# Scaled sum of the second ternary layer moved from DVE to ACT and Pool, with a new order of Pool's work

## The diff under test

The scaled sum of the second layer is split. ACT scales the integers out of PSUM into a new SBUF tile y2 (hidden_scaled, signal s_y2s), and Pool adds y2 to xs (residual, signal s_x1). PE, which reuses p_tok, waits for s_y2s in place of s_x1 there. The product of the token's scale and the weight's mean, a DVE instruction in scales, is applied by ACT: in the copy of the broadcast scales of the first layer, and in a one-column activation ahead of hidden_round for the second. Pool's list is reordered: rstd of the second adapter stands after the first send block of an iteration, the residuals of sequence i-3 after the second send block and after the third, and residual_and_bias acts on sequence i-3 at the iteration's end where it acted on i-4 after the first send block.

```diff
--- before.py
+++ after.py
@@ -119,6 +119,7 @@
         cb = [sb(f"cb{n}", [P, 2, S]) for n in range(2)]
         sbuf_s = [sb(f"act{n}", [P, FC, S]) for n in range(2)]
         q2 = sb("q2", [P, 4, TB])
+        y2 = sb("y2", [P, TB, D])
         zb = sb("zb", [P, TB, F])
         q2T = sb("q2T", [P, FC, S], BF16)
 
@@ -226,7 +227,7 @@
         s_zaT = sem("s_zaT"); s_qT = sem("s_qT"); s_rbT = sem("s_rbT"); s_deq = sem("s_deq")
         s_h = sem("s_h"); s_g = sem("s_g"); s_c0 = sem("s_c0"); s_tap = sem("s_tap"); s_diag = sem("s_diag"); s_conv = sem("s_conv"); s_silu = sem("s_silu")
         s_sT = sem("s_sT"); s_q2 = sem("s_q2"); s_zb = sem("s_zb"); s_zbT = sem("s_zbT")
-        s_q2T = sem("s_q2T"); s_y2 = sem("s_y2"); s_x1 = sem("s_x1")
+        s_q2T = sem("s_q2T"); s_y2 = sem("s_y2"); s_y2s = sem("s_y2s"); s_q2w = sem("s_q2w"); s_x1 = sem("s_x1")
         s_x1b = sem("s_x1b"); s_x1T = sem("s_x1T"); s_x1Te = sem("s_x1Te"); s_zk = sem("s_zk")
         s_zr = sem("s_zr"); s_yk = sem("s_yk"); s_mvc = sem("s_mvc"); s_rsc = sem("s_rsc")
         s_xf = sem("s_xf"); s_xfT = sem("s_xfT"); s_xfTe = sem("s_xfTe"); s_rows = sem("s_rows")
@@ -494,6 +495,11 @@
                     ins = pool.tensor_tensor(x1b[:, j, :], xs[:, TB * b + j, :], bup[b % 2][:], op=ALU.add)
                 ins.then_inc(s_x1b, 1)
 
+            def residual(b, j):
+                t = TB * b + j
+                pool.wait_ge(s_y2s, t + 1)
+                pool.tensor_tensor(xs[:, t, :], xs[:, t, :], y2[:, j, :], op=ALU.add).then_inc(s_x1, 1)
+
             def send(h, k):
 
                 lo, hi = tiles_of(h)
@@ -511,18 +517,21 @@
             for i in range(NB + 2):
                 run_group(send, i - 6, 0)
                 run_group(send, i - 7, 3)
-                run(residual_and_bias, i - 4)
+                run(rstd, i - 4, mv_c, rstd_c, s_mvc, s_rsc)
                 run_group(send, i - 6, 1)
                 run_group(send, i - 7, 4)
-                run(rstd, i - 4, mv_c, rstd_c, s_mvc, s_rsc)
+                run(rstd, i, mv_a, rstd_a, s_mva, s_rsa)
+                run(residual, i - 3, 0)
                 run_group(send, i - 6, 2)
                 run_group(send, i - 7, 5)
-                run(rstd, i, mv_a, rstd_a, s_mva, s_rsa)
+                run(residual, i - 3, 1)
+                run(residual_and_bias, i - 3)
             send(1, 0)
-            residual_and_bias(NB - 2)
             send(1, 1)
             rstd(NB - 2, mv_c, rstd_c, s_mvc, s_rsc)
+            residual(NB - 1, 0)
             send(1, 2)
+            residual(NB - 1, 1)
             residual_and_bias(NB - 1)
             send(1, 3)
             rstd(NB - 1, mv_c, rstd_c, s_mvc, s_rsc)
@@ -587,7 +596,7 @@
                 pe.wait_ge(s_qT, b + 1)
                 pe.wait_ge(s_q1, b + 1)
                 for j in range(TB):
-                    ins = pe.transpose(p_ad(b)[:, j * P:(j + 1) * P], q1[:, 2, j:j + 1].to_broadcast([P, P]), ident[:])
+                    ins = pe.transpose(p_ad(b)[:, j * P:(j + 1) * P], q1[:, 3, j:j + 1].to_broadcast([P, P]), ident[:])
                 ins.then_inc(s_rbT, 1)
 
             def up_pair(b, p):
@@ -620,7 +629,7 @@
                 if b == 0:
                     pe.wait_ge(s_wscale, 2)
                 if b:
-                    pe.wait_ge(s_x1, TB * (b - 1) + j + 1)
+                    pe.wait_ge(s_y2s, TB * (b - 1) + j + 1)
                 if j == 0:
                     if p_tok_use["places"]:
                         pe.wait_ge(s_dest, p_tok_use["places"])
@@ -697,7 +706,7 @@
                 pe.wait_ge(s_mask, h + 1)
                 if h < EARLY_GROUPS:
                     out_ = p_tok
-                    pe.wait_ge(s_x1, TB * p_tok_use["sequence"] + 1)
+                    pe.wait_ge(s_y2s, TB * p_tok_use["sequence"] + 1)
                     p_tok_use["places"] = h + 1
                 else:
                     out_ = p_a
@@ -805,7 +814,7 @@
                 pe.wait_ge(s_table, 1)
                 experts(0)
                 pe.wait_ge(s_dest, EARLY_GROUPS)
-                pe.wait_ge(s_x1, TB * NB)
+                pe.wait_ge(s_y2s, TB * NB)
                 x_by_width(0)
 
             def steps(first, to):
@@ -920,10 +929,11 @@
                 act.wait_ge(s_rbT, b + 1)
                 if b >= 2:
                     act.wait_ge(s_g, NP * (b - 1))
-                copy(deq_bc[b % 2][:], p_ad(b)[:, 0:S]).then_inc(s_deq, 1)
+                act.activation(deq_bc[b % 2][:], p_ad(b)[:, 0:S], ACT.Identity, scale=wmean[:, 0:1]).then_inc(s_deq, 1)
 
             def hidden_round(b, j):
                 act.wait_ge(s_q2, TB * b + j + 1)
+                act.activation(q2[:, 2, j:j + 1], q2[:, 3, j:j + 1], ACT.Identity, scale=wmean[:, 1:2]).then_inc(s_q2w, 1)
                 if b:
                     act.wait_ge(s_zbT, TB * (b - 1) + j + 1)
                 else:
@@ -937,6 +947,14 @@
                     act.wait_ge(s_y2, TB * (b - 1) + j + 1)
                 act.activation(q2T[:, :, j * P:(j + 1) * P], p_tok[:, j * F:(j + 1) * F].rearrange("p (c t) -> p c t", c=FC),
                                ACT.Identity, bias=-MAGIC).then_inc(s_q2T, 1)
+
+            def hidden_scaled(b, j):
+                act.wait_ge(s_y2, TB * b + j + 1)
+                act.wait_ge(s_q2w, TB * b + j + 1)
+                if b:
+                    act.wait_ge(s_x1, TB * (b - 1) + j + 1)
+                act.activation(y2[:, j, :], p_tok[:, j * F:j * F + D], ACT.Identity,
+                               scale=q2[:, 2, j:j + 1]).then_inc(s_y2s, 1)
 
             def adapter1_x(b):
                 act.wait_ge(s_x1T, b + 1)
@@ -1014,11 +1032,13 @@
                 run(hidden_round, i - 3, 1)
                 run(normed_rows, i - 5, 0)
                 run(normed_rows, i - 5, 1)
+                run(hidden_scaled, i - 3, 0)
                 run(silu, i - 2, 1)
                 if i == 2:
                     weight_integers(1, w2f, ternary2)
                 run(hidden_integers, i - 3, 1)
                 run(silu, i - 2, 2)
+                run(hidden_scaled, i - 3, 1)
                 run(silu, i - 2, 3)
                 run(normed_by_width, i - 4)
                 run(conv_centre, i - 1, 0)
@@ -1099,10 +1119,9 @@
                     ins = dve.scalar_tensor_tensor(o[:, j, :], y[:, j, :], rs[:, j:j + 1], be[:], ALU.mult, ALU.add)
                 return ins
 
-            def scales(q, w_mean, signal):
+            def scales(q, signal):
 
                 link(dve.tensor_scalar(q[:, 3, :], q[:, 0, :], QUANT_MIN, 1.0 / QMAX, ALU.max, ALU.mult))
-                dve.tensor_scalar(q[:, 2, :], q[:, 3, :], w_mean, None, ALU.mult)
                 dve.reciprocal(q[:, 1, :], q[:, 3, :]).then_inc(signal, 1)
 
             def adapter0_stats(b):
@@ -1119,7 +1138,7 @@
                     dve.wait_ge(s_rbT, b)
                 link(norm(p_ad(b), ya, ya, mv_a, rstd_a, ga0[b % 2], be0[b % 2]))
                 link(dve.tensor_reduce(q1[:, 0, :], ya[:], AX_X, ALU.max, apply_absolute_value=True))
-                scales(q1, wmean[:, 0:1], s_q1)
+                scales(q1, s_q1)
 
             def dequant_pair(b, p):
                 m = NP * b + p
@@ -1159,13 +1178,7 @@
                 if b:
                     dve.wait_ge(s_zb, TB * (b - 1) + j + 1)
                 link(dve.tensor_reduce(q[:, 0, :], p_tok[:, j * F:(j + 1) * F], AX_X, ALU.max, apply_absolute_value=True))
-                scales(q, wmean[:, 1:2], s_q2)
-
-            def hidden_residual(b, j):
-                dve.wait_ge(s_y2, TB * b + j + 1)
-                t = TB * b + j
-                dve.scalar_tensor_tensor(xs[:, t, :], p_tok[:, j * F:j * F + D], q2[:, 2, j:j + 1],
-                                         xs[:, t, :], ALU.mult, ALU.add).then_inc(s_x1, 1)
+                scales(q, s_q2)
 
             def adapter1_stats(b):
                 dve.wait_ge(s_yk, b + 1)
@@ -1420,13 +1433,11 @@
                 run(adapter1_stats, i - 4)
                 run(conv_sides, i - 2, 2)
                 run(adapter0_stats, i)
-                run(hidden_residual, i - 3, 0)
                 run(adapter1_norm, i - 4)
                 run(dequant_pair, i - 1, 0)
                 if i - 5 < ROUTE[EARLY_GROUPS - 1][1]:
                     run_group(destinations, i - 5)
                 run(adapter0_norm, i)
-                run(hidden_residual, i - 3, 1)
                 run(dequant_pair, i - 1, 1)
                 run(conv_sides, i - 1, 0)
                 run(keep_logits, i - 4)
```

## The computation

```python
# layer 0: adapter + LayerNorm, then a feed-forward with ternary weights
n  = layernorm(x + relu(x @ W1[id] + b1[id]) @ W2[id] + b2[id]) * gamma[id] + beta[id]
h  = bit_linear(n, w1)                      # 256 -> 1024, activations rounded to 8 bits per token
h  = silu(depthwise_conv1d(h, conv_w, conv_b))   # 3 taps along the tokens
x  = x + bit_linear(h, w2)                  # 1024 -> 256
# layer 1: second adapter, then 16 experts with 4 chosen for each token
xf = layernorm(x + relu(x @ Wd[id] + bd) @ Wu[id] + bu) * g[id] + b[id]
combine = route(xf, router_weight, router_bias)     # sigmoid, groups, top 4
x  = x + sum_e combine[:, e] * (silu(xf @ w_gate[e].T) * (xf @ w_up[e].T)) @ w_down[e].T

def bit_linear(x, w):                       # scale_x = max|x| / 127 per token, scale_w = mean|w|
    return (round(x / scale_x) @ clip(round(w / scale_w), -1, 1).T) * scale_x * scale_w
```

## Where the time went without the edit

| what | value |
|---|---|
| median of 3 runs | 379.48 us (376.02 to 379.63) |
| profiled execution | 376.68 us, span 374.8 us |
| busy in the span | PE 315.4, DVE 274.2, ACT 202.7, POOL 179.8 us |
| busy in 105 to 120 us (of 15.00) | PE 15.00, DVE 14.62, ACT 12.34, POOL 2.08 us |
| busy in 165 to 180 us (of 15.00) | PE 13.00, DVE 14.28, ACT 13.03, POOL 10.42 us |
| busy in 180 to 195 us (of 15.00) | PE 10.01, DVE 11.15, ACT 3.49, POOL 10.62 us |
| busy in 240 to 300 us (of 60.00) | PE 59.92, DVE 34.63, ACT 28.75, POOL 45.79 us |
| an indirect DMA of a send block on Pool | 1002 ns, and 0.3 us of issue before it |
| an add of 128x256 on Pool (L494) | 817 ns |
| scales by w_mean on DVE (L1105), in 60 to 120 us | 10 of them, 2.2 us, 220 ns each |

### Profiler output for the unedited kernel

How to read it: one execution, slowest core, us unless ns; L and a number is a source line. 1 busy time by engine, 2 the same in 40 slices (tenths; PEclk the granted TensorE clock), 3 DMA queues, 4 the chain that set the end, 5 groups by cost and what they waited for, 6 DMA issues and landing times.

```text
span 374.8 us, 7219 instructions
## 1 busy us (share of the span) xinstructions
PE 315.4 (84%) x1793; PEld 251.8 (67%) x1793; DVE 274.2 (73%) x913; ACT 202.7 (54%) x403; POOL 179.8 (48%) x223
## 2 busy tenths in 40 slices
PE   0851979999999767997596478999999999999995
PEld 0430658787979556886485356878888888888732
DVE  1377699999999999989965845783465556555695
ACT  1245787858787954899326337655544343434301
POOL 3420001131313014778477627777777777776630
PEclk9985799999999995998978969999999999999999
DMA  7723566545766302434172275797965554679697
GB/s 259 165 60 84 141 89 216 149 167 133 211 133 209 36 0 60 125 91 136 42 149 106 73 198 156 231 233 201 296 195 170 149 156 136 199 216 373 212 366 245
DMA packets 56119, 61.52 MB, mean 164 GB/s; under 512 B 10754, under 2 KB 51213, under 8 KB 56080
## 3 DMA queue, kind: packets, MB, share of 16 engines
q1 hardware_dynamic: 46400, 40.78, 41.2%
q0 software_dynamic: 6864, 16.86, 12.6%
q10 hardware_dynamic: 2816, 3.42, 2.7%
HBM read 39.85 MB, written 23.15 MB: 168 GB/s over the span
## 4 chain that ended last, share of the span: by engine, by line
DVE 38%; PE 33%; issue 10%; POOL 8%; DMA 6%; ACT 2%; SPq 2%; DVEq 0%; POOLq 0%; ACTq 0%
PE p_tok L778 13%; PE p_tok L800 6%; DVE cb L1147 5%; DVE q L1161 5%; POOL done L539 5%; DVE gb L1136 4%; DVE cb L1152 4%; PE p_pair L769 3%; DMA rows<-done 2%; DVE ya L1099 2%; POOL sent L506 2%; DVE ya L1095 2%; DMA w2b<-in_l_w2b 2%; DVE bn_a L1087 2%; DVE q L1121 1%
## 5 line engine op out<-in xcount | busy, mean ns | idle before, releaser
L778 PE MATMUL p_tok<-gate_up,x1T 128*128 x316 | 82.6, 384 | 0.0
L506 POOL DMA_INDIRECT sent<-rows,dest x64 | 64.1, 1002 | 27.8 <-issue 18.0
L1369 DVE SCALAR_TENSOR_TENSOR ya<-zk,act,p_tok 128x128 f32<-128x128 f32 x79 | 27.4, 347 | 50.6 <-ACT zk L977 50.1
L778 PEld LDWEIGHTS p_tok<-gate_up,x1T 128*128 128x128 f32 x316 | 54.7, 193 | 4.9 <-issue 0.6
L800 PE MATMUL p_tok<-down,za 128*128 x158 | 48.0, 387 | 0.1
L856 ACT ACTIVATE x1T<-p_pair 128x256 f32<-128x256 f32 x79 | 30.2, 382 | 32.7 <-PE p_pair L769 32.6
L977 ACT ACTIVATE zk<-p_tok 128x128 f32<-128x128 f32 x79 | 21.9, 278 | 35.8 <-PE p_tok L778 35.8
L539 POOL DMA_INDIRECT done<-zb,home x31 | 31.1, 1004 | 10.9 <-issue 4.6
L769 PE MATMUL p_pair<-ident,act 128*128 128x128 f32 x158 | 30.9, 279 | 5.5 <-DMA act<-sent 5.5
L769 PEld LDWEIGHTS p_pair<-ident,act 128*128 128x128 f32 x158 | 22.4, 145 | 13.4 <-issue 5.8
L875 ACT ACTIVATE cb<-gb,convs 128x256 f32<-128x256 f32 x48 | 26.1, 593 | 5.2 <-DVE gb L1136 4.9
(11 more groups left out here) (244 smaller groups left out, 734.4 us busy)
## 6 DMA issues: line engine op xcount, KB each, us to landing
act<-sent SPq DMA_DIRECT2D x79, 129.0 KB, 2.3
gate_up<-in_gate_upT SPq DMA_DIRECT2D x4, 1024.0 KB, 7.7
rows<-done SPq DMA_DIRECT2D x8, 512.0 KB, 7.5
sent<-pad SPq DMA_DIRECT2D x17, 129.0 KB
ga<-in_l_gamma SPq DMA_DIRECT2D x16, 128.0 KB, 4.1
be<-in_l_beta SPq DMA_DIRECT2D x16, 128.0 KB, 5.4
down<-in_downT SPq DMA_DIRECT2D x4, 512.0 KB, 8.7
xTb<-in_xT SPq DMA_DIRECT2D x7, 256.0 KB, 3.1
```

The costliest lines, as they stand in the source:

```text
L506: pool.indirect_dma_start(out=sent[:, :], in_=rows[:, t % RT, c, :], in_offset=None, out_offset=bass.IndirectOffsetOnAxis(ap=dest[:, t, c: ...
L778: ins = pe.matmul(p_tok[:, n % 2 * 512:n % 2 * 512 + 2 * HI], xTe[n % 2][:, k, :], gate_up[:, bass.ds(e, 1), k, :], start=k == 0, stop=k = ...
L1369: dve.scalar_tensor_tensor(he[n % 2], sg[n % 2], xr[n % XR][:, D + 1:D + 2], p_tok[:, n % 2 * 512 + HI:n % 2 * 512 + 2 * HI], ALU.mult, AL ...
```

## Timing with the edit

Change in run time: +3.5%.

The changed kernel takes 391.14 us (median of 4 runs, 390.29 to 392.81) against 378.34 us before: ratio 1.0347, 95% interval 1.0314 to 1.038, some 13 us slower. The prediction had the direction and the range (377 to 393 us), but its point, 386 us, was about 5 us short: it had put the loss at 6.5 us over the 379.5 us known then.

A forecast was written before the change was run, and what follows sets the result against it. It took DVE, with PE as full, to bound the kernel until about 180 us, then Pool's sends. Pipeline near zero, last early send about 8 us later, less an earlier release: about 6.5 us, giving 386 us, range 377 to 393.

The forecast's parts named there:

- the scaled copy ahead of the silu makes the next matmuls wait about 1.5 us: ACT's order: 0.4 us of copy and 0.84 us of silu run after the matmuls the copy awaits, so PE waits about 1.5 us.
- a plain period gets 0.6 us longer: Pipeline iterations without routing, 18.3 us each: PE has only about 0.8 us of slack, so the period grows 0.6 us.
- the iterations with routing are each 1.2 us shorter, so that the pipeline comes out near zero: Three iterations that DVE alone was taken to bound: each 1.2 us shorter, together with the longer plain periods near zero.
- Pool's order and adds cost about 8 us at the last early send: On Pool: a 5.2 us send block falls behind the LayerNorm factor, four residuals add 3.2 us; last early send about 8 us later.
- less an earlier release by DVE: DVE releasing Pool's work earlier was to reduce the send's delay of about 8 us to about 6.5 us at the end.
- the end follows the last early send: Expert stage: PE is full from the first expert tile after Pool's early sends, so delaying that start delays the end.

## Looking back

### Why the direction was right and the size too small

**The main cause: two places in in-order lists.** The change made the kernel 3.47% slower. Moving ACT's scaled copy of tile 1 behind the silu of the convolved pair took it to 2.24%, moving Pool's LayerNorm factor back behind the second send block to 2.18%, and both together to 0.80%. The two single gains, 1.23% and 1.29%, add up to the 2.67% that both give, within the intervals. What was moved off DVE, the work that ACT and Pool got for it and the rest of Pool's new order account for the 0.8% that is left, whatever its parts.

**Step "the scaled copy ahead of the silu makes the next matmuls wait about 1.5 us": right, 1.30 us measured.** The scaled copy waits for matmuls of PE that in PE's list come after the convolution. The silu behind it could have run while PE did those matmuls. After the change, PE waited 7 times for this silu, 8.7 us in all; with the copy behind the silu one wait of 0.9 us was left, as in the kernel before.

**Step "a plain period gets 0.6 us longer": right, 0.77 us measured** (18.36 to 19.13 us). At the factor of sequence 2 the pipeline was 3.7 us late (115.34 against 111.64 us).

**Step "the iterations with routing are each 1.2 us shorter, so that the pipeline comes out near zero": wrong, and it is most of the miss.** The prediction credited DVE's 1.2 us wherever routing makes DVE the fullest engine. The LayerNorm factor on Pool for sequences 2 to 5, once an iteration, shows what came of it: before at 111.64, 138.63, 159.24 and 181.94 us, after at 115.34, 142.08, 164.38 and 189.89 us. The three iterations between them changed by -0.3, +1.7 and +2.8 us, +4.3 us together and not -3.6 us. Over the three together DVE's busy time fell by only 0.9 us (66.89 to 66.01 us), and its idle time rose by 5.1 us (3.41 to 8.54 us). DVE's waits in them, first after the change, then before it (us in total, times, longest us):

```profile
DVE gb L1155 <- PE p_pair L612: 3.3, 2, 2.9
DVE bn_c L1107 <- PE p_c L681: 2.5, 1, 2.5
```

```profile
DVE xs L1167 <- PE p_tok L643: 1.0, 1, 1.0
```

A busy engine is not a free-running one: the stall of ACT's order goes on in these iterations (PE waited for the silu in each, 3.9 us in the three), and PE comes later with the matmuls that DVE needs. With ACT's order mended the 2.9 us wait was 1.5 us, the 2.5 us wait was 0.6 us, and the factor of sequence 5 was back at 182.06 us. Two more things are in these iterations. Pool's adds lengthened DVE's work: the convolution pairs at 175.90 and 177.67 us took 1.85 and 1.81 us, where such a pair alone takes 0.87 us. And PE ran at half its clock, which the prediction did not look at: the granted clock was 0.50 (1.2 GHz) from 148.1 to 157.1 us, after PE had been idle for 3.99 us up to 146.70 us.

```profile
152.58 1.95 PE L638 MATMUL p_tok<-ident,act 128*128 128x128 f32 x8
```

This group takes 1.07 us at full clock. The 2.5 us wait follows at the end of that iteration, the one that got 1.7 us longer. With Pool's factor put back behind the second send block, the profile has the full clock there, no such wait, and 19.95 us in place of 22.30 us. But the kernel before also had 9 us at 0.50 in this iteration and needed 20.61 us, and with ACT's order mended it had 6 us at 0.50 and needed 20.20 us, so the low clock alone does not make the wait. With one profile of each kernel, how the 1.7 us divide between the clock and the two orders stays open.

**Step "Pool's order and adds cost about 8 us at the last early send": right.** From the factor of sequence 5 to the last early send Pool took 30.15 us before and 37.65 us after, 7.5 us more. With the factor put back behind the second send block it took 32.32 us: the factor's place is 5.3 us, where 5.2 us had been forecast, and the rest, mainly the adds, is 2.2 us, where 3.2 us had been. Pool's order alone, put into the kernel before, cost 1.23% (4.7 us) and moved the last early send by 5.5 us, 4.8 us of them behind that factor. The add of y2 into xs for sequence 5, behind two send blocks, also held PE: its transposes of xs started at 167.69 us before and at 177.51 us after, having waited 3.11 us for Pool.

```profile
177.51 0.66 PE L664 MATMUL p_c<-ident,xs 128*128 128x128 f32 x4 [3.11 <-POOL xs L501]
```

No loss at the send is shown for this wait: DVE worked without a wait from 171.26 us to the statistics of sequence 5, and with ACT's order mended the same wait was 3.9 us and the factor on time.

**Step "less an earlier release by DVE": wrong in sign.** The prediction took 1.5 us off for it, though its own working had put the pipeline near zero; DVE's statistics of sequence 5 came 8 us later. With the measured 7.95 and 7.5 us in place of -1.5 and 8, the sum is 15.45 us at the send, as the profiles show; by the timed ratio the difference is 13.1 us, as the two profiled executions lie at opposite ends of their kernels' runs.

**Step "the end follows the last early send": right.** In all eight kernels profiled here the span ended 161.8 to 163.8 us after the start of that send (162.7 us before, 163.5 us after the change), while the send itself moved over 15 us.

**Why taking 1.2 us a period off DVE gave nothing.** With both orders mended the plain period was still 18.40 us, against 18.36 us before. Two things took the gain. First, PE needs nearly the whole period: its busy time from 60 to 120 us was 58.34 of 60 us before, so 0.5 us a period was all there was to win, and with both orders mended PE waits 0.6 us in each period for ACT's copy of xfT, which stands behind the scaled copy. With both adds put back on DVE from the new tile the period was 18.42 us, the same. Second, DVE got part of the work back as longer instructions: with Pool's add beside it the LayerNorm pair took 1.35 us, without it 0.88 us.

**What stays open.** With both orders mended 0.8% (about 3 us) is left. In the pipeline it shows in the last iteration with routing, from the factor of sequence 4 to that of 5: 24.95 us against 22.70 us. Of these 2.25 us, 1.5 us are more idle time of DVE (3.37 us against 1.88 us), with waits of 1.46 us for PE and 0.84 us for ACT, and 0.8 us are more busy time, though DVE has less to do. Its two convolution pairs take 3.62 us beside Pool's adds:

```profile
165.12 1.81 DVE L1166 SCALAR_TENSOR_TENSOR cb<-gb,convs,cb 128x256 f32<-128x256 f32 x2 [0.84 <-ACT cb L884]
165.90 0.73 POOL L501 TENSOR_TENSOR xs<-xs,y 128x256 f32<-128x256 f32 x1
166.72 1.67 POOL L495 TENSOR_TENSOR x1b<-xs,bup 128x256 f32<-128x256 f32 x2
166.85 1.81 DVE L1171 SCALAR_TENSOR_TENSOR cb<-gb,convs,cb 128x256 f32<-128x256 f32 x2
```

Alone, a pair is 0.87 us, 1.74 us for the two. In the kernel before, Pool's bias addition fell at 171.11 us, mostly beside a reduction from PSUM that kept its 1.21 us, and one convolution pair took 1.35 us. I read this shift of the collision as a part of the remainder; no run isolates it, and it is not the whole. With all adds on DVE only one pair was lengthened (1.74 us), and yet that iteration, from DVE's statistics of sequence 4 to those of 5, took 25.58 us: DVE then waited 2.0 us for the scaled copies and 1.1 us for Pool. Doing the last two sequences' adds on DVE left 0.57% (0.27 to 0.88), and doing all of them there 0.77%, so Pool's adds alone are not the remainder.

### What to carry to other kernels

When work is put into another engine's in-order list, ask for each new instruction that waits what stands behind it and is ready already; here one copy of 0.47 us, placed one step too early, cost 1.2%, with a 1.3 us wait that another engine took each period. A long block without dependences (here four indirect DMAs) belongs ahead of a wait that it can fill, not behind it. And before crediting relief of the busiest engine, look at how full the second one is: here PE, with 58.34 of 60 us, left at most 0.5 us a period.

### What the runs showed of the hardware

What Pool does lengthens some DVE instructions and not others. Beside a Pool add of 0.80 us, a DVE pair with two SBUF operands (xf from yk and be) took 1.35 us in place of 0.88 us, and two convolution pairs beside 2.4 us of Pool adds took 3.62 us in place of 1.74 us. DVE's reduction from PSUM beside Pool's bias addition kept its time; all 16 of them took 1.21 or 1.22 us in the kernel before:

```profile
171.11 1.67 POOL L494 TENSOR_TENSOR x1b<-xs,bup 128x256 f32<-128x256 f32 x2
171.44 1.21 DVE L1161 TENSOR_REDUCE q<-p_tok 128x1 f32<-128x1024 f32 x1
```

The Trainium skill, page "SBUF — State Buffer", section "Who interferes with whom", states that a DVE instruction with two SBUF inputs contends with a GpSimd instruction that reads SBUF, and that one with at most one SBUF input outside the two-port modes does not; the rows above agree with the first half, and with the second for an input in PSUM. The Trainium skill, page "Perfetto Trace Analysis", section "Optimizing Scalar/DVE Operations", warns that as the two share an SBUF read port, moving work between them might not help; this case agrees: the add moved to Pool lengthened DVE's pair by 0.47 us, and the scaled sum that left DVE had taken 0.38 us there in the chain.

DVE's scales step on 128x2, with one SBUF input, was lengthened too: 0.37 us beside Pool's add (with both orders mended), against 0.17 us in the kernel before and with all adds on DVE. No run shows by which mode or port.

```profile
100.33 0.73 POOL L501 TENSOR_TENSOR xs<-xs,y 128x256 f32<-128x256 f32 x1 [2.95 <-ACT y L956]
100.72 0.37 DVE L1124 TENSOR_SCALAR q<-q 128x2 f32<-128x2 f32 x1
```
